# Staging the routed experts' weights in 216 parts spread over the steps of attention

## The edit

The 24 whole matrices become 216 parts: 8 row tiles of each gate and up matrix, 11 of each down matrix. The loop goes over the first 896 steps in groups of four. It waits until s_pv has reached the group's first step, then issues the part or parts that fall due. load_pair(p) is issued at the group that starts with step 128(p-1), ahead of that group's wait on s_pv and behind a wait until pair p-1 has been projected. The gathers wait for 216 copies in place of 24.

```diff
+NPC = 2 * NDT + NFT
...
-            def stage(e):
-
+            def stage(i):
+
+                e, t = i // NPC, i % NPC
                 rows = slice(128 * e, 128 * (e + 1))
-                gp.dma_start(out=wgb[rows, :].rearrange("p (t f) -> p t f", f=F),
-                             in_=wg[e].rearrange("(t p) f -> p t f", p=128)).then_inc(s_stg, 16)
...
+                if t < 2 * NDT:
+                    m, t = t // NDT, t % NDT
+                    gp.dma_start(out=(wgb, wub)[m][rows, t * F:(t + 1) * F],
+                                 in_=(wg, wu)[m][e, 128 * t:128 * (t + 1), :]).then_inc(s_stg, 16)
+                else:
+                    t -= 2 * NDT
+                    gp.dma_start(out=wdb[rows, t * D:(t + 1) * D],
+                                 in_=wd[e, 128 * t:128 * (t + 1), :]).then_inc(s_stg, 16)
 
             gp.wait_ge(s_xn, NTF - 10)
             load_pair(1)
-            for p in range(2, NPAIR):
-                if p == 2:
+            done = 0
+            for u in range(0, SPP * (NPAIR - 1), 4):
+                p = u // SPP + 1
+                if u % SPP == 0 and p > 1:
+                    gp.wait_ge(s_proj, NJOB * (p - 1))
+                    load_pair(p)
+                if u:
+                    gp.wait_ge(s_pv, u)
+                else:
                     gp.wait_ge(s_qk0, NQK)
                     gp.wait_ge(s_v0, 8)
-                else:
-                    gp.wait_ge(s_proj, NJOB * (p - 2))
-                load_pair(p)
-                for e in ((0,), (1,), (2,), (3, 4), (5,), (6, 7))[p - 2]:
-                    stage(e)
+                till = NPC * E * (u + 4) // (SPP * (NPAIR - 1))
+                for i in range(done, till):
+                    stage(i)
+                done = till
...
-            gp.wait_ge(s_stg, 16 * 3 * E)
+            gp.wait_ge(s_stg, 16 * NPC * E)
```

## The program it belongs to

```python
def attn(x):                    # 16 heads of 64, wq, wk, wv, wo are circulant
    Q, K, V = circulant(x, wq), circulant(x, wk), circulant(x, wv)
    out = softmax(Q @ K.T / 8) @ V          # per head, 4096 keys
    return circulant(out, wo)

def ffn(x):                     # 8 experts, top 2 per token, D 1024, F 1408
    w, i = top_k(softmax(x @ gate_w.T), 2);  w = 2.5 * w / w.sum()
    y = sum(w[e] * ((silu(x @ w_gate[e]) * (x @ w_up[e])) @ w_down[e]) for e in i)
    return y + (silu(x @ sw_gate) * (x @ sw_up)) @ sw_down   # shared, width 2816

x = x + attn(layernorm(x))
x = x + ffn(layernorm(x))
```

## Where the time went without the edit

| what | value |
|---|---|
| median of 3 runs | 2531.09 us |
| lowest and highest | 2519.04 and 2817.25 us |
| the profiled execution's own time | 2515.23 us |
| its span (slowest core) | 2513.7 us, the cores from 2487.4 to 2513.7 us |
| TensorE busy | 2299.6 us (91%) |
| ScalarE busy | 1244.0 us (49%) |
| VectorE busy | 794.2 us (32%) |

### One profiled run, no edit

The page is one execution under the profiler, slowest core; times in us unless marked ns, Lnnn a source line. Parts: engine busy times, 40 slices in busy tenths (PEclk is TensorE's granted clock), DMA queues, the critical chain, the costliest instruction groups (busy, mean ns, idle before and its releaser), DMA issues.

```text
span 2513.7 us, 51707 instructions; the slowest of 8 cores (2487.4 to 2513.7 us)
## 1 busy us (share of the span) xinstructions
PE 2299.6 (91%) x19749; PEld 1339.8 (53%) x19749; DVE 794.2 (32%) x1183; ACT 1244.0 (49%) x1466; POOL 226.3 (9%) x249
## 2 busy tenths in 40 slices
PE   4799989998899979989998997999999999998799
PEld 3445454544445444543344444767777777763344
DVE  6433334432343334435562111111111111114321
ACT  5699989998798969996611100111121111111110
POOL 1000000010001000030202201000001000002200
PEclk9899999999999999999999998999999999999899
DMA  8593979389994993062259629998999999948841
GB/s 231 101 109 66 152 143 105 49 96 109 112 108 53 109 109 44 2 143 77 84 110 192 151 84 294 332 333 303 323 325 329 326 332 328 328 143 190 192 125 57
DMA packets 90985, 427.25 MB, mean 170 GB/s; under 512 B 7408, under 2 KB 7424, under 8 KB 78592
## 3 DMA queue, kind: packets, MB, share of 16 engines
q0 software_dynamic: 52688, 329.04, 61.7%
q1 hardware_dynamic: 38064, 94.91, 11.2%
HBM read 482.66 MB, written 122.68 MB: 241 GB/s over the span
## 4 chain that ended last, share of the span: by engine, by line
PE 80%; DMA 8%; issue 5%; DVE 4%; ACT 2%; DVEq 0%; another core or an unknown queue 0%; SPq 0%; POOL 0%; ACTq 0%; POOLq 0%
PE psO L641 17%; PE psD L785 8%; PE psGU L768 8%; PE psGU L761 8%; PE psS L623 8%; PE psP L597 6%; PE psD L737 6%; PE psGU L722 4%; PE psP L603 4%; PE psGU L715 4%; PE psX L657 2%; ACT PT L882 2%; DMA x1a<-x1s 1%; PE psP L556 1%; DMA gB<-ysd,sloti 1%
## 5 line engine op out<-in xcount | busy, mean ns | idle before, releaser
L882 ACT ACTIVATE PT<-psS 128x1024 bf16<-128x1024 f32 x1024 | 989.0, 1029 | 158.5 <-PE psS L623 149.8
L641 PE MATMUL psO<-PT,Vp 64*128 64x512 bf16 x4096 | 656.9, 383 | 48.2 <-DVE osb L985 28.7
L894 ACT ACTIVATE gs_sb<-psGU 128x512 bf16<-128x512 f32 x226 | 130.1, 575 | 750.5 <-PE psGU L761 416.6
L623 PE MATMUL psS<-QTp,KTp 64*128 64x512 bf16 x2048 | 412.6, 383 | 22.4 <-issue 11.0
L641 PEld LDWEIGHTS psO<-PT,Vp 64*128 64x128 bf16 x4096 | 227.6, 94 | 244.3 <-issue 196.4
L1046 DVE TENSOR_TENSOR prodR<-psGU,gs_sb 128x512 bf16<-128x512 f32 x138 | 89.3, 647 | 555.7 <-PE psGU L768 541.3
L768 PE MATMUL psGU<-xsT,wuR 128*128 128x256 bf16 x2024 | 245.2, 274 | 12.1 <-DVE prodR L1046 12.1
L761 PE MATMUL psGU<-xsT,wgR 128*128 128x256 bf16 x2024 | 245.8, 274 | 5.9 <-DMA wuR<-wub,widx 5.9
L785 PE MATMUL psD<-wdR,prodR 128*128 128x512 bf16 x1012 | 223.1, 380 | 3.4 <-DVE prodR L1046 1.0
L993 DVE RECIPROCAL invl<-osb 64x128 f32<-64x128 f32 x256 | 221.4, 912 | 3.1
L768 PEld LDWEIGHTS psGU<-xsT,wuR 128*128 128x128 bf16 x2024 | 198.8, 98 | 36.0 <-issue 12.4
(11 more groups left out here) (146 smaller groups left out, 1374.7 us busy)
## 6 DMA issues: line engine op xcount, KB each, us to landing
wgb<-wg POOLq DMA_DIRECT2D x8, 2816.0 KB, 43.7
wub<-wu POOLq DMA_DIRECT2D x8, 2816.0 KB, 70.7
wdb<-wd POOLq DMA_DIRECT2D x8, 2816.0 KB, 95.1
wS<-sgu POOLq DMA_DIRECT2D x22, 1024.0 KB
xst<-xf SPq DMA_DIRECT2D x32, 512.0 KB, 7.8
xsd<-zt SPq DMA_DIRECT2D x1, 11776.0 KB, 127.1
xsN<-xsd SPq DMA_DIRECT2D x23, 512.0 KB
ysd<-yb SPq DMA_DIRECT2D x46, 256.0 KB, 17.7
```

Source lines behind the costliest of these rows:

```text
L623: mm = pe.matmul(psS[g % 2][:, h * 512:(h + 1) * 512], KTp[b][rows, kt * 128:(kt + 1) * 128], QTp[b][rows, c * 512:(c + 1) * 512], start=T ...
L641: mm = pe.matmul(psO[:, o:o + 512], Vp[b][rows, kt, 64 * head:64 * head + 128], PT[rows, g % NPT, o:o + 512], start=(kt == 0 and not secon ...
L882: act.activation(PT[:, g % NPT, :], psS[g % 2][:], AF.Exp, bias=-12.0, scale=0.125).then_inc(s_exp, 1)
```

## A guess before measuring

TensorE was taken to bound attention, busy 124.01 of 131.40 us per pair, ScalarE close behind. Spreading -30 us and late weights +65 us (57 waiting, some 8 lowered clock) gave +35 on about 2525: 2560 us, range 2522 to 2605.

## Measured

The kernel now needs 0.62% more time.

| | kernel before | changed kernel |
|---|---|---|
| median | 2523.66 us (14 runs) | 2542.19 us (14 runs) |
| lowest | 2517.57 us | 2535.28 us |
| ratio of the runs, 95% interval | | 1.0062 (1.0038 to 1.0087) |
| profiled: median span of the cores, by die | 2501.3 and 2501.3 us | 2526.4 and 2524.7 us |
| attention's last value product, core 0 | 1263.1 us | 1289.4 us |

The change makes the kernel 0.6% slower, about 16 us by the ratio; the ratio leaves out executions in which a die runs at a lower granted clock, the medians of the table do not. In the profiled executions the cores end some 24 us later. By the end of attention core 0 is 26 us behind, and the median of the eight cores 22 us (1283.4 against 1261.1 us), so the difference is made there.

A forecast was written before the change was run, and what follows sets the result against it.

The forecast's parts named there:

- the two opposing effects: In attention, spreading the staging copies gives back 30 us while late projection weights cost 65 us, +35 us in sum.
- The late load: At each pair's start in attention, TensorE waits for projection weights asked for too late; with the clock, 65 us.
- six waits of 9 to 10 us: At the starts of pairs in attention, TensorE idles until the late-issued weights land; six times, 57 us.
- the lowered clock behind them: After each of the six idle stretches in attention, TensorE runs at a lowered clock; some 8 us together.
- The gain of spreading: In attention, most of the two long stretches under bursts of six comes back, light ones gain a little time; 30 us less.
- a little is added to the light ones: In attention's stretches with bursts of three, evenly spread copies add a little time; counted within the 30 us gain.
- a full DMA share: Under attention's burst of six, share 1.00: pair 150.90 against 131.40 us, clock 0.94, issue waits in the heavy stretches.

## Review

### Why the prediction was wrong

The forecast was 2560 us (2522 to 2605), +35 us over an assumed 2525 us, as the difference of a loss of 65 us (the pair's weights come late) and a gain of 30 us (the bursts of copies are gone). The kernel took 2542.19 us, ratio 1.0062 (1.0038 to 1.0087), +16 us. The direction, the two opposing effects and the range held. The size did not: the gain was put too low, and the loss a little too high.

The main cause of the measured outcome: the change asks for a pair's projection weights only about four steps before TensorE needs them. With the 216 spread parts kept and the load asked for one pair earlier, the kernel took 2473.84 us, ratio 0.9827 (0.9813 to 0.9841) to the kernel before. The late load thus costs 2.35%, 59 us, and eats the whole gain of spreading, 44 us. In the kernel before TensorE had no wait for these weights; after the change it has six, 63.7 us in sum on core 0.

**The late load, forecast 65 us: nearly right.** The forecast had six waits of 9 to 10 us, 57 us, and 8 us for the lowered clock behind them. The trace after shows six waits for cqp, the query projection's weights, of 63.7 us in sum on core 0 (53.9 us on the core with the least). One was 20.3 us, the other five 8.7 us in the mean. The long one was not foreseen: it falls into the zero fill of xsd, one DMA of 11.8 MB into the buffer of the routed tokens, which shares the DMA engines (222 GB/s, share 1.08 in that stretch). The clock cost some 3 us behind a wait, more than the 1.3 us assumed. Waits and clock together come to more than the timed 59 us. In the medians of the cores the end of attention moved by 67 us (1283.4 against 1216.3 us with the early load), and the rest of the difference was not traced. The window of the long wait, core 0:

```profile
247.00:268.00 21.00, 0.62 (x6) 0.19 (x4) 0.00 (x0) 1.98 (x3) 0.00 (x0) 0.63 1.08 222
```

**The gain of spreading, forecast 30 us: this is the step that failed.** The prediction said that most of the two long stretches (two bursts of six matrices each) comes back and a little is added to the light ones (bursts of three). It was sized on one light pair (131.4 us) and one heavy pair (150.9 us), and on two rows of TensorE's waits on issue, 24.1 us, where a third row on the same core has another 10.7 us. The six pairs of before, from 240.85 to 1082.69 us on core 0, take 841.8 us, and six of 131.4 us take 788.4 us. So 53 us lay there, and not in the stretches with a burst of six alone: the pair under the zero fill (138.9 us) and one with a burst of only three (136.7 us) had their part. And spreading added nothing to the light pairs: with the spread parts and the early load the three pairs behind the zero fill take 131.4 us each at a DMA share of 0.60 to 0.63. The timed gain is 44 us, 14 us more than forecast; the pair under the zero fill kept some 5 us.

**Why the bursts cost.** The prediction saw that waits on issue (idle time before which the profile shows nothing that TensorE waited for) and a lower clock go with a full DMA share, but not where. On core 0 before, TensorE has no such wait between 511 and 600 us, with the DMA engines full, and 11.6 us between 600 and 661 us, still full. The difference is TensorE's program: late in a pair come the value projections, short matmuls in large number. Three windows of the kernel before show it (us; PE, PEld, DVE, ACT, POOL; clock, DMA share, GB/s): sparse program and full DMA, dense program and idle DMA, and both dense and full.

```profile
381.00:430.00 49.00, 44.89 (x390) 22.22 (x390) 18.60 (x25) 45.01 (x48) 3.44 (x5) 1.00 1.01 108
470.00:511.00 41.00, 39.37 (x678) 25.89 (x674) 13.68 (x19) 38.81 (x41) 0.00 (x0) 1.00 0.01 2
610.00:661.00 51.00, 41.41 (x594) 26.31 (x588) 12.85 (x18) 34.60 (x36) 0.25 (x1) 0.87 1.02 108
```

Only the third has waits on issue and a lowered clock: TensorE is busy 41.41 of 51 us at a clock of 0.87. The runs confirm that it takes both (waits on issue of core 0). Bursts of whole matrices issued at step 60 of a pair, so that they fall on the dense part, raised these waits from 36.4 to 76.3 us and ended attention 55 us later on core 0; the time itself was too noisy to tell (ratio 1.0229, 0.992 to 1.054). The small parts in the old bursts showed no difference (ratio 1.0031, 0.9965 to 1.0096, waits 40.4 us). Whole matrices spread one by one gave, by the times, a third of the gain (ratio 0.9944, 0.9898 to 0.9990, waits 22.0 us), and the small parts spread evenly with the early load gave the 44 us, with 4.9 us of such waits.

What TensorE waits for there is its own instructions, which come over DMA queues too; the trace says so by the places of the waits. Two of them on core 0 before, and the DMA queue named instruction between 604 and 606 us (packets, MB, share):

```profile
606.73 0.29 PE L603 MATMUL psP<-cvp,xnT 64*128 64x128 bf16 x4 [2.90 <-issue]
...
616.48 0.39 PE L623 MATMUL psS<-QTp,KTp 64*128 64x512 bf16 x2 [2.14 <-issue]
```

```profile
q8 instruction: 1, 0.02, 3.4%
```

Core 0 has 12 waits on issue of more than 1 us in attention. Counted in all recorded instructions of TensorE and its sequencer, the second of the two shown comes 258 behind the first, and any two of the 12 lie a multiple of 256 apart, to within 2; the other seven cores show the same. In each of the 12 a packet of 16 KB of that queue starts 2.2 to 2.7 us before the wait ends. With the bursts moved onto the dense part both hold for all 32 such waits of core 0 (2.2 to 2.8 us). So TensorE stops where one block of 256 instructions ends and the next is not there yet. That queue moves 3 packets in 44 us of the sparse program and 5 in 51 us of the dense one, so the dense program asks for blocks more often. By the Trainium skill, "Runtime: NRT & Kernel Launch", section "Instruction fetch mechanics", each sequencer fetches blocks of its program through a DMA queue of its own while it executes the one before, and this is mostly hidden. The traces agree as long as the DMA engines have gaps (under 1 us of such waits in attention after, on core 0), and not where they are full and the program is dense. No run changed the instruction traffic alone, so what a given amount of it costs was not measured.

### What to carry to other kernels

When a loop's loads are spread over its steps, check each load's notice against its time to landing: here TensorE had work for 2 us or so behind the first issue of a load that took some 11, and it cost more than the spreading gave. Keep background copies off the stretches where an engine runs many short instructions, or issue them in small pieces paced by progress, so that the DMA engines never stay full. And when a net effect is small, look for two large ones: here +16 us was -44 and +59 us, and the row of waits by releaser showed both at once. For the size of a gain, add up every stretch that the change touches, not one good and one bad.

### What the runs showed of the hardware

- A DMA share of 0.60 to 0.63, in parts of 256 and 352 KB, cost TensorE nothing in a pair of 131.4 us. A share of 1.0 cost nothing either while TensorE issued some 390 matmuls in 49 us; where it issued 594 in 51 us, TensorE was idle for 9.6 us of them. The waits on issue there come a multiple of 256 of its instructions apart, with a 16 KB packet of an instruction queue starting 2.2 to 2.7 us before each ends.
- Cutting 2816 KB copies into 8 or 11 cost the DMA engines nothing visible: the pair under the burst of six moved 110 GB/s in parts and 108 GB/s in whole matrices.
- Across a wait of 9 us the granted clock fell to 0.50. It was 0.50 in the 6.6 us behind it and 0.93 in the 8 us after those.
